# Joining the expert stage to the attention's program: shared memory, first expert's weights loaded and split in the attention's last batches, x kept in SBUF

### What does this kernel compute?

```python
x = x + xattn(layernorm(x), ctx, ctx, mask, Wq, bq, Wk, bk, Wv, bv, Wo, bo)
x = x + attn(layernorm(x), q1_w, q2_w, k1_w, k2_w, v_w, c_w, lambda_q1, lambda_k1, lambda_q2, lambda_k2)
x = x + ffn(layernorm(x), combine_weights, top_idx, W1, b1, W2, b2)

def ffn(hidden_states, combine_weights, top_idx, W1, b1, W2, b2):
    x = hidden_states.reshape(-1, d)                 # 1024 x 256
    tok = top_idx.T                                  # 8 x 512
    gathered = x[tok]
    h = gelu(einsum('ecd,edf->ecf', gathered, W1) + b1[:, None, :])
    out_e = einsum('ecf,efd->ecd', h, W2) + b2[:, None, :]
    w = combine_weights[tok, e_ids]
    weighted = (out_e * w[..., None]).reshape(-1, d)
    return zeros_like(x).at[tok.reshape(-1)].add(weighted)
```

### What does the change do?

- The expert stage is no longer a program of its own: `expert_programs` returns the parts of each engine, and the attention's program calls them. Its tiles are laid over the attention's memory, so that a tile may be written once what lies under it is no longer read. Its PSUM tiles are the attention's (`acc` is the two score tensors).
- SyncE loads the indices, b1, b2 and expert 0's weights once batch 1 has been scored (2 MB of weights and 1 MB of b2), and expert 1's weights once batch 2 has been scored. Expert 2's load waits only for expert 0's split.
- VectorE converts the indices at the first step of batch 3 and splits expert 0's weights in steps 1 to 8 of that batch, both parts by itself. GpSimd makes the iota ahead of batch 2.
- x2 is not stored and not loaded again: the last addition reads `x_in` where it is. The store of x2 stood in SyncE's order in front of the transfers of the next batch's negated maxima (`load_max`).
- b1 comes from the host in columns, so that its transposing on TensorE and copying on ScalarE go.
- In the tail ScalarE takes the root for batch 2's layer norm in front of the last squares instead of behind them, and VectorE normalizes batch 2 behind the inverse root of batch 3 instead of in front of it.

```diff
 def attention_stage(...)
+        memory = ExitStack()
+        sb, close = allocator(nc, memory, "s_")
...
         close(2)
+        memory.close()
...
+        experts = expert_programs(nc, ctx, ident, score4, ring3, low, x_in, xn2, combine_weights, top_idx, W1, b1, W2, b2, out)
         block = ctx.enter_context(nc.Block())
@@ sync
+            load_tables, load_expert, run_experts = experts.sync(sp)
+            load_max(2)
+            sp.wait_ge(scored, NEXP * 2)
+            load_tables()
+            load_expert(0, 0)
+            store_xn2(0)
+            load_max(3)
+            sp.wait_ge(scored, NEXP * 3)
+            load_expert(1, 1)
             for b in range(1, B):
-                if b >= 2:
-                    store_xn2(b - 2)
-                store_x2(b - 1)
-                if b + 1 < B:
-                    load_max(b + 1)
-            store_xn2(B - 2)
-            store_x2(B - 1)
-            store_xn2(B - 1)
-            sp.wait_ge(x2_stored, 16 * B)
-            sp.wait_ge(xn2_stored, 16 * B)
+                store_xn2(b)
+            run_experts()
@@ gpsimd
+            make_iota, run_experts = experts.gpsimd(pool)
             for b in range(B):
+                if b == 2:
+                    pool.wait_ge(v_ready, 2 * B)
+                    make_iota()
...
+            pool.wait_ge(xn2_stored, 16 * B)
+            run_experts()
@@ tensor
             project_out(B - 1)
+            clear_sums, run_experts = experts.tensor(pe)
+            pe.wait_ge(exp_done, NEXP * B)
+            clear_sums()
+            run_experts()
@@ scalar
+            x_roots(B - 2)
             square(B - 1, NG - 2)
             take_den(B - 1, NG - 1)
             square(B - 1, NG - 1)
-            x_roots(B - 2)
             roots(B - 1)
             x_roots(B - 1)
+            experts.scalar(act)
@@ vector
+            number_tokens, split_first, run_experts = experts.vector(dve)
             for b in range(B):
                 for n in range(NEXP):
+                    if b == B - 1 and n == 0:
+                        number_tokens()
+                        dve.wait_ge(scored, NEXP * (B - 1))
+                    if b == B - 1 and 1 <= n <= PIECES:
+                        split_first(n - 1)
...
             cross_terms(B - 1, NG - 1)
-            normalize_out(B - 2)
             take_var(B - 1)
             inverse(B - 1)
+            normalize_out(B - 2)
             scale_heads(B - 1, 0)
             scale_heads(B - 1, 1)
             residual(B - 1)
             normalize_out(B - 1)
+            run_experts()
@@ experts, vector
+            def number_tokens():
+                dve.wait_ge(idx_loaded, 16)
+                dve.memset(zeros[:], 0.0).then_inc(consts_set, 1)
+                dve.tensor_scalar(idx_clamped[:], idx[:], NTOK - 1, None, ALU.min).then_inc(idx_set, 1)
+                dve.tensor_copy(idx_f[:], idx[:].rearrange("p t e -> p e t")).then_inc(idx_set, 1)
+                dve.wait_ge(iota_set, 1)
+                dve.tensor_copy(iota[:], iota_i[:]).then_inc(iota_set, 1)
+
+            def split_first(k):
+                dve.wait_ge(w_loaded[0], 32)
+                dve.tensor_copy(w_hi[0][:, k, :], raw_piece(0, k)).then_inc(w_hi_done, 1)
+                dve.wait_ge(w_hi_done, k + 1)
+                dve.tensor_sub(w_lo[0][:, k, :], raw_piece(0, k), w_hi[0][:, k, :].bitcast(F32)).then_inc(w_split, 1)
...
-            weights(0, 0, range(PIECES))
-            rows(0, 0)
-            rows(0, 1)
-            dve.wait_ge(b2_loaded, 16)
+                rows(0, 0)
+                rows(0, 1)
+                dve.wait_ge(iota_set, 2)
+                dve.wait_ge(idx_set, 2)
+                dve.wait_ge(b2_loaded, 16)
@@ experts, scalar
-            act.wait_ge(b1_turned, 1)
-            act.activation(b1_cols[:], shared[0][:, 0:P], ACT.Copy).then_inc(b1_done, 1)
-            act.wait_ge(b1_done, 1)
...
-            weights(0, 0, 0, range(PIECES))
+            act.wait_ge(b_loaded, 16)
             rows(0, 0)
             rows(0, 1)
```

More of the change, by code:

```diff
@@ L922, in self_ring, with attention_stage @@
     return first, then
-def attention_stage(nc, x, ctx_t, packed_cross, packed_q, mask, mask_rows, q_parts, k_parts, x1, packed, lambdas, parts, x2, xn2):
+def attention_stage(nc, x, ctx_t, packed_cross, packed_q, mask, mask_rows, q_parts, k_parts, x1, packed, lambdas, parts, xn2,
+                    combine_weights, top_idx, W1, b1, W2, b2, out):
     NT = NTOK // P
@@ L942, in attention_stage @@
         cross = cross_programs(nc, ctx, ident, score4, ring3, low, x, ctx_t, packed_cross, packed_q, mask, mask_rows, q_parts, k_parts, x1)
-        sb, close = allocator(nc, ctx, "s_")
+        memory = ExitStack()
+        sb, close = allocator(nc, memory, "s_")
         def sem(name):
@@ L1022, in attention_stage @@
         rooted = sem("rooted")
-        x_var, x_std, x_normed, x2_stored = sem("x_var"), sem("x_std"), sem("x_normed"), sem("x2_stored")
+        x_var, x_std, x_normed = sem("x_var"), sem("x_std"), sem("x_normed")
         x_rstd, xn2_stored = sem("x_rstd"), sem("xn2_stored")
+        experts = expert_programs(nc, ctx, ident, score4, ring3, low, x_in, xn2, combine_weights, top_idx, W1, b1, W2, b2, out)
         block = ctx.enter_context(nc.Block())
@@ L1074, in batch_in @@
                 load(4 * b + 3)
[L1076 to L1079, removed]
             def store_xn2(b):
@@ L1700, with expert_programs @@
 PIECES = 8
-def moe_stage(nc, x2, xn2, combine_weights, top_idx, W1, b1, W2, b2, out):
+Experts = namedtuple("Experts", "sync gpsimd tensor scalar vector")
+def expert_programs(nc, ctx, ident, score, ring, low, x_in, xn2, combine_weights, top_idx, W1, b1, W2, b2, out):
     NT = NTOK // P
-    with ExitStack() as ctx:
-        def sb(name, shape, dt):
-            return ctx.enter_context(nc.sbuf_tensor("e_" + name, shape, dt))
+    with ExitStack() as memory:
+        sb, close = allocator(nc, memory, "e_")
         def sem(name):
             return ctx.enter_context(nc.semaphore("e_" + name))
-        def psum(name, shape):
-            return ctx.enter_context(nc.psum_tensor("e_" + name, shape, F32))
+        h_lo = sb("h_lo", [P, FC, CAP], F32R)
+        h = sb("h", [P, 2, CAP], F32)
+        v_hi = sb("v_hi", [P, 2, D], F32R)
+        v_lo = sb("v_lo", [P, 2, D], F32R)
+        close(0)
+        w1, w2, w_hi, w_lo, g, weight = [None, None], [None, None], [None, None], [None, None], [None, None], [None, None]
+        b2_all = sb("b2_all", [P, E, D], F32)
+        iota = sb("iota", [P, NTOK], F32)
+        g[1] = sb("g1", [P, ST, D], F32)
+        sb("kept_x_in", [P, NT, D], F32)
+        sb("kept_xn_out", [P, 2, D], F32)
+        biased = sb("biased", [P, 2, D], F32)
+        iota_i = sb("iota_i", [P, NTOK], I32)
+        w_hi[1] = sb("w_hi1", [P, PIECES, 512], F32R)
+        w_lo[1] = sb("w_lo1", [P, PIECES, 512], F32R)
+        weight_rows = sb("weight_rows", [P, E, ST, E], F32)
         idx = sb("idx", [P, ST, E], I32)
@@ L1718, in moe_stage @@
         idx_f = sb("idx_f", [P, E, ST], F32)
[L1719 to L1723, removed]
-        zeros = sb("zeros", [1, 512], BF16)
[L1725 to L1732, removed]
+        zeros = sb("zeros", [1, 512], BF16)
+        b1_cols = sb("b1_cols", [P, E * FC], F32)
+        for i in range(2):
+            weight[i] = sb(f"weight{i}", [P, ST], F32)
+        sb("unused3", [P, 352], F32)
+        g[0] = sb("g0", [P, ST, D], F32)
@@ L1733, in moe_stage @@
+        onehot = sb("onehot", [P, 2, NTOK], F32R)
+        close(1)
+        w1[0] = sb("w1_0", [P, DC, FF], F32)
+        w2[0] = sb("w2_0", [P, FC, D], F32)
+        w_hi[0] = sb("w_hi0", [P, PIECES, 512], F32R)
+        w_lo[0] = sb("w_lo0", [P, PIECES, 512], F32R)
+        w1[1] = sb("w1_1", [P, DC, FF], F32)
+        w2[1] = sb("w2_1", [P, FC, D], F32)
+        h_hi = sb("h_hi", [P, FC, CAP], F32R)
         gT_hi = sb("gT_hi", [P, DC, CAP], F32R)
         gT_lo = sb("gT_lo", [P, DC, CAP], F32R)
-        h = sb("h", [P, 2, CAP], F32)
@@ L1736, in moe_stage @@
[L1736 to L1746, removed]
+        close(2)
@@ L1747, in moe_stage @@
+        x_out = w2[0][:]
+        ph = ring[0:2]
+        shared = [ring[2][:], low[:].rearrange("p m q -> p (m q)")]
         pt = shared[1]
         po = [shared[i][:, 0:D] for i in (0, 1, 0, 0)]
-        acc = psum("acc", [P, NT, D])
-        idx_loaded, b_loaded, b2_loaded, x_loaded = sem("idx_loaded"), sem("b_loaded"), sem("b2_loaded"), sem("x_loaded")
+        acc = [score[k // 4][:, k // 2 % 2, k % 2, :] for k in range(NT)]
+        acc_banks = [score[k // 2][:, k % 2, :, :] for k in range(4)]
@@ L1752, in moe_stage @@
+        idx_loaded, b_loaded, b2_loaded = sem("idx_loaded"), sem("b_loaded"), sem("b2_loaded")
         w_loaded = [sem(f"w_loaded{i}") for i in range(2)]
@@ L1754, in moe_stage @@
         weights_in = [sem(f"weights_in{i}") for i in range(2)]
```

(130 more changed lines are left out.)

### What does the profiler show before the change?

One profiled execution on the slowest core, in us unless ns is written; L12 is line 12 of the kernel. 1 busy time (PEld: TensorE's weight loads), 2 busy tenths in 40 slices (PEclk: granted clock), 3 DMA queues, 4 the chain that ended last, 5 costly groups with the idle time before them and its releaser, 6 DMA issues. The chain is left out here.

```text
span 1463.3 us, 39165 instructions
## 1 busy us (share of the span) xinstructions
PE 1366.2 (93%) x16495; PEld 847.5 (58%) x16495; DVE 1022.6 (70%) x1808; ACT 849.6 (58%) x1146; POOL 350.6 (24%) x494
## 2 busy tenths in 40 slices
PE   4999999999999999999999999998888659999998
PEld 2445555555555555555555554354655349898987
DVE  5677777777777777777777897365664346776765
ACT  2337777776777776777776778832556333323331
POOL 5213333101133101133201000440444243232200
PEclk8999999999999999999999999999999869999999
DMA  8845655533356523355433220286200073222200
GB/s 291 272 158 184 210 168 189 164 95 113 124 166 196 166 86 125 107 187 186 158 101 99 70 82 19 78 273 219 92 11 24 29 241 103 80 73 72 72 1 29
DMA packets 83452, 186.96 MB, mean 128 GB/s; under 512 B 10232, under 2 KB 39256, under 8 KB 81240
## 3 DMA queue, kind: packets, MB, share of 16 engines
q1 hardware_dynamic: 70040, 141.48, 29.1%
q10 hardware_dynamic: 10368, 37.75, 8.0%
q0 software_dynamic: 2880, 5.38, 1.5%
HBM read 136.31 MB, written 47.71 MB: 126 GB/s over the span
## 5 line engine op out<-in xcount | busy, mean ns | idle before, releaser
L783 DVE TENSOR_REDUCE max_parts<-ring 128x1 f32<-128x512 f32 x1024 | 642.9, 686 | 192.9 <-PE ring L551 192.2
L710 ACT ACTIVATE prob<-score 128x1024 f32<-128x1024 f32 x512 | 521.0, 1025 | 104.3 <-PE score L597 104.2
L610 PE MATMUL low<-prob,val 128*17 128x256 f32 x4096 | 320.4, 385 | 0.3 <-ACT head_out L704 0.2
L551 PE MATMUL ring<-stack,qs 64*128 64x512 f32 x1024 | 274.0, 494 | 9.7 <-DMA stack<-mask_rows 8.6
L551 PEld LDWEIGHTS ring<-stack,qs 64*128 64x128 f32 x1024 | 111.5, 183 | 220.8 <-issue 118.8
L597 PEld LDWEIGHTS score<-qs,stack 64*128 64x128 f32 x2048 | 213.8, 185 | 27.4 <-ACT prob L710 15.2
L597 PE MATMUL score<-qs,stack 64*128 64x256 f32 x2048 | 225.7, 282 | 0.0
L335 POOL CAST k_part<-k_full 128x256 fp32r<-128x256 f32 x134 | 53.4, 398 | 351.3 <-ACT k_full L676 307.5
L512 PE MATMUL ring<-ctxr,weights 128*32 128x256 f32 x1792 | 117.4, 379 | 0.0
L610 PEld LDWEIGHTS low<-prob,val 128*17 128x17 f32 x4096 | 68.0, 95 | 70.5 <-ACT prob L710 0.6
L337 POOL TENSOR_TENSOR k_part<-k_full,k_part 128x256 fp32r<-128x256 f32 x134 | 98.4, 734 | 10.8
(11 more groups left out here) (224 smaller groups left out, 1856.8 us busy)
## 6 DMA issues: line engine op xcount, KB each, us to landing
stack<-k_parts SPq DMA_DIRECT2D x192, 256.0 KB
ctxr<-in_ctx ACTq DMA_DIRECT2D x72, 512.0 KB, 3.6
k_parts<-k_part SPq DMA_DIRECT2D x64, 512.0 KB, 4.0
e_w<-in_L_ffn_W SPq DMA_DIRECT2D x16, 1024.0 KB, 7.5
s_stack<-attn_parts SPq DMA_DIRECT2D x48, 256.0 KB, 4.2
attn_parts<-s_prob SPq DMA_DIRECT2D x32, 256.0 KB, 3.8
qs<-q_parts SPq DMA_DIRECT2D x36, 64.0 KB
stack<-mask_rows SPq DMA_DIRECT2D x64, 32.0 KB
```

Of the source, the lines that this page charges most:

```text
L551: pe.matmul(bank[:], qs[64 * j:64 * j + ROWS, V % QU, pair, qh * P:(qh + 1) * P], stack[V % 2][64 * j:64 * j + ROWS, pair, chunk * 512:(ch ...
L610: mm = pe.matmul(acc[32 * hq:32 * hq + DH + 1, :], val[U // QU % 2][:, kt, 4 * (U % QU) + hq, :], prob[s % 4][:, hq % 2, hq // 2, :], star ...
L710: act.activation(prob[s % 4][:], score[s % 2][:], ACT.Exp).then_inc(exp_done, 1)
L783: dve.tensor_reduce(max_parts[:, m // NMAX % 2, 4 * j + 2 * pair + qh, chunk:chunk + 1], ring[SLOT["max", m] % RING][:], AX.X, ALU.max).th ...
```

### How long did it take before?

| | us |
|---|---|
| median of 3 runs | 1468.22 |
| lowest, highest | 1467.8, 1468.3 |
| the profiled execution's own time | 1465.05 |
| its span in the profile | 1463.3 |
| TensorE busy | 1366.2 (93%) |
| VectorE busy | 1022.6 (70%) |
| ScalarE busy | 849.6 (58%) |
| GpSimd busy | 350.6 (24%) |

### What did the forecast say?

No engine saturated where the change acts; a chain of dependent steps at the attention's end and the experts' start sets the time. 1.1 + 3.0 + 3.2 + 1.3 - 1.0 = 7.6 us, so 1460.6 us, range 1456.5 to 1464.5.

### What happened to the run time?

The edit hardly moved the run time (-0.26%).

| | before | changed |
|---|---|---|
| median of 20 runs each | 1467.34 us | 1463.93 us |
| lowest, highest | 1464.57, 1471.42 | 1458.93, 1467.42 |
| the profiled execution's own time | 1465.05 | 1465.33 |
| its span | 1463.3 | 1463.6 |
| TensorE, VectorE busy | 1366.2, 1022.6 us | 1370.1, 1030.1 us |

The ratio is 0.9974, 95% interval 0.9967 to 0.9982: faster by 3.8 us (2.6 to 4.8), where 7.6 us were forecast; the two medians in the table differ by 3.4 us. The time lies in the range, the gain is half of the forecast.

What follows compares the result with a forecast made beforehand.

Steps and rivals of the forecast that it cites:

- The seam: From the last xn2 store to the first expert matmul: gather some 3 us sooner, turns and splits 3.2 us sooner.
- 3.0 for the gather: Start of the experts: with indices, iota and constants ready, the first gather needs only the landed store, some 3 us sooner.
- 3.2 for the weights: Before the first expert matmul: weights already split in batch 3, two turns and their splits need about 5 us, 3.2 sooner.
- the gather's 8.3 us: Start of the experts: first gather issue to turn stays 8.3 us, as the next expert's 2 MB still flow beside it.
- The rows of maxima: Start of batch 3: negated maxima no longer queue behind the x2 store, so TensorE's 1.33 us wait goes.
- The tail's root: End of the attention: the 1.28 us table load, taken before the last squares, leaves about 1.1 us.
- VectorE's work in batch 3: Batch 3: about 9 us of splitting and 1.2 us of tables on a mostly idle VectorE, costing 1 us.
- The rival named in the forecast: Batch 3: expert loads and splits push each step out a microsecond, 12 in all, about 1473 us; chance of slower 0.02.

### Why was the prediction right in direction and twice too large?

The main cause of the measured gain is the seam between attention and experts, shortened by 5.8 us: from the last xn2 store to the first expert matmul 16.2 and 16.4 us in two traces of the changed kernel, 21.9 and 22.2 us before. Missing from the 7.6 us forecast are above all 2.0 to 2.2 us in the tail, where the projection ran at half the clock (the forecast had no term for the clock), 1.1 to 1.7 us in batch 3, where the stretch grew by 2.1 to 2.7 us and not by 1.0, and 0.9 us in batch 2. The experts' own stretch is 0.8 us shorter, for a reason that no run isolates. The size of the gain is itself uncertain: measured again on another chip the changed kernel took 1461.9 us against 1467.5, by the ratio (0.9959) a gain of 6.0 us (3.8 to 8.1), where the first measurement gave 3.8 us (2.6 to 4.8).

- **The seam (forecast 6.2 us sooner: 3.0 for the gather, 3.2 for the weights).** Right, 5.8 us measured. With the weights loaded only behind the last store and split in the wait for the gathered rows, everything else as in the changed program, the way was 19.4 us: so about 2.7 us come from the joined program with its ready indices, and 3.1 us from weights that are loaded and split beforehand. The forecast said that the gather's 8.3 us would stay "as the next expert's 2 MB still flow beside it". They did (8.5 and 8.8 us in two traces), and this is a cost: with expert 2's load held until expert 0's rows were split, first gather to first turn took 7.1 us and the whole way 14.7 us.
- **The rows of maxima (1.3 us).** Right: the scores behind them start 1.4 us sooner and no longer wait for a DMA.
- **The tail's root (1.1 us).** Right in itself, and hidden: the copy of the variance follows its product after 1.13 us instead of 2.26 us. When the clock stayed up for the projection, the tail took 15.39 us against 16.51. But in both traces of the changed kernel the projection ran at the slow clock, 5.6 and 5.9 us against 3.66: 2.0 and 2.2 us lost where the root gave 1.1. Leaving out the kernel with extra matmuls in the gaps, there are seven traces of the changed kernel and its variants: in six the projection took 5.3 to 5.9 us, in one 3.66 us, as in the two of before. The root's place alone is not the cause, since with the root put back the projection took 5.3 us in the one trace taken. Why it falls on the slow clock in one execution and not in another, and whether the change makes it likelier, is open.
- **VectorE's work in batch 3 (forecast cost 1.0 us).** Of the forecast's terms the most mis-sized: 2.1 us measured, and up to 2.7 with the clock. The forecast counted VectorE's idle time and its order. It missed that GpSimd masks and sums in the same steps and is on the path: TensorE's variance product waits for ScalarE's squares, and these for GpSimd's sum. The ten traces fall into groups (us; the last column is the granted clock in batch 3):

  | traces | GpSimd's sum | batch 3's first scores to batch 2's variance product | from there to batch 3's | clock |
  |---|---|---|---|---|
  | before, two | 0.72, 0.73 | 6.94 | 25.74 | falls to 0.50 |
  | changed, no splits, one | 0.74 | 6.98 | 24.36 | 1.00 |
  | changed, no splits, two | 1.49 | 7.74 | 24.35 | 1.00 |
  | changed, splits, two | 0.74 | 8.10 | 24.54, 24.55 | 1.00 |
  | changed, splits, three | 1.82, 1.83 | 9.06 | 25.68 to 26.36 | falls to 0.50 |

  Two costs add up. The splits cost 1.1 to 1.3 us up to batch 2's variance product (8.10 against 6.98, 9.06 against 7.74) and 0.2 us behind it: a mask beside a split took 1.09 against 0.63 us. The conversion of the tables costs 0.8 to 1.0 us more in the executions in which GpSimd's sum is stretched by it (1.49 us with no split near it, 0.74 us in the others). The fall of the clock is no cost of the change in itself, as both traces of before have one too, and where it falls it takes 1.1 to 1.8 us of the second stretch. Both traces of the changed kernel proper are of the last group.
- **The Trainium skill**, page "SBUF — State Buffer", section "SBUF: two separate sides", says that VectorE and GpSimd share one pair of ports, as an exclusive lock: when VectorE runs in a two-port mode, or has two SBUF inputs while GpSimd reads SBUF, the one that starts first holds the pair for its whole instruction and the other waits. The traces agree that one of the two waits: beside each other either the sum took 0.74 us and the conversion of the indices 0.66, or the conversion 0.1 us and the sum 1.49 us or more. Which of them waits is not to be read from the starts: the sum's is recorded 0.1 us ahead of the conversion's in all eight traces.
- **Batch 2 (not in the forecast).** Batch 0's projection to batch 1's takes 37.5 to 37.8 us in all eight traces of changed kernels and 36.7 us in the two of before. The way up to batch 1's variance product is the same (21.06 us); there the granted clock falls to 0.50 for some 3 us in all eight, and in neither of before. As the kernel without early weight loads shows it too (37.55 us), these loads are not its cause; the loads of the tables and the iota in that batch were not taken out. Whether the change is the cause, two like traces of before can't tell.
- **The rival named in the forecast** (expert loads holding up the stack's small transfers, each step of batch 3 a microsecond later) did not come: the scores behind those transfers come earlier, and batch 3 as a whole was pushed out by 2.1 to 2.7 us, not by 12.

The repairs of two costs of the change spoil each other. Moving the splits out of batch 3 into the gather's wait freed batch 3 (31.3 us) but let expert 2's load start in the middle of the gather: 20.7 us from the last store to the first expert matmul, 1464.0 us in all, nothing won. With that load held back as well, the kernel took 1459.4 us, ratio 0.9946 (0.9933 to 0.9959); with the load held and the splits left in batch 3, 1460.2 us, 0.9955 (0.9943 to 0.9968). The two intervals overlap, so the order of these two is not settled, and both overlap the changed kernel's second measurement (0.9945 to 0.9974): that they are faster than it stands on the stretches, not on the times.

### What carries over to other kernels?

Work moved into an idle engine is paid for by the engine that shares its way to memory: before filling VectorE's gaps with casts and two-input SBUF operations, look at what GpSimd does in the same steps and whether anyone waits for it. When a buffer comes free earlier, ask which load that starts and what flows at that moment; a prefetch issued at 1177.0 us and first read at 1239.1 took 1.4 to 1.7 us from a gather that everybody waited for. Compare traces of kernels that differ by 0.3% stretch by stretch, between events of one trace, and take more than one trace: here the profiled spans (1463.3 and 1463.6) hid a gain of 3.8 us, and a stretch of the same work differed by 1 us with which of two engines waited.

### What did the runs show of the hardware?

- TensorE's granted clock goes with most of the spread between executions of one kernel: the changed one took 1458.9 to 1467.4 us with mean clocks of 0.981 to 0.975, and over its 20 executions time and clock correlate at -0.78. In the tail, windows of the second trace of the changed kernel (columns: stretch, busy us of TensorE, its weight loads, VectorE, ScalarE, GpSimd, granted clock, DMA share, GB/s):

```profile
1150.00:1158.00 8.00, 4.88 (x112) 3.09 (x104) 1.63 (x4) 4.59 (x8) 4.00 (x5) 1.00 0.00 0
1158.00:1162.00 4.00, 1.14 (x16) 0.46 (x12) 2.94 (x5) 0.42 (x1) 0.00 (x0) 0.76 0.00 0
1162.00:1166.00 4.00, 3.10 (x32) 1.38 (x28) 1.38 (x2) 0.00 (x0) 0.00 (x0) 0.50 0.22 70
1166.00:1170.00 4.00, 4.00 (x42) 2.05 (x38) 0.00 (x0) 0.00 (x0) 0.00 (x0) 0.50 0.00 0
1170.00:1174.00 4.00, 2.58 (x32) 1.02 (x24) 1.95 (x7) 0.20 (x1) 0.00 (x0) 0.93 0.00 0
```

  TensorE sat idle for 2.3 us before its variance product and for 2.9 us behind it, and the clock went from 2.4 to 1.2 GHz; it came back only near 1170, after the spreading and much of the projection had run at 1.2 GHz.
- Matmuls of a single row in the gaps did not keep the spreading at the full clock (3.64 us, as without them; 1.91 us where the clock is full).
- Gather descriptors that GpSimd issues take 0.95 to 1.1 us each, and 1.4 to 1.5 us while VectorE subtracts two SBUF tiles without a pause.
